# Attention head pair by head pair, with the next pair's projections made between its groups

## The edit

The groups go head pair, chunk, key tile. Norm 1 of all 16 tiles stands in front, with the projections of pair 0 (and the values of pairs 0 and 1) between its tiles. The projections of pair p+1 are issued step by step between the 36 groups of pair p, and share two PSUM banks (p_pj) with the squared norms, the bounds, the turned attention and the output projection. Norm 1 and its turned tiles move from VectorE to ScalarE, gamma and beta are put on in place by VectorE; squares and most value copies move to VectorE. Values come 256 columns at a time and without a bias matmul; the bias is added when the attention output is turned. Queries, keys of a pair and the normalised input of the whole sequence stay resident. Of the output projection 8 half tiles of 32 stay in the attention (pair 7), 24 come between the first up projections. In front and attention 32 tiles of sums of |w| are left (76 before), 64 are done by ScalarE in the MLP stage. The memory map is laid out anew. The diff, cut to its core:

```diff
+    p_pj = [ps(f"p_pj{i}", [128, 512], F32, stB) for i in range(2)]
...
-    a_jobs = []
-    for _c in range(4):
-        _u, _q = [("qk", _c, u) for u in range(8)], [("v", _c, q) for q in range(4)]
-        if _c == 0:
-            a_jobs += _u + _q
-        elif _c < 3:
-            for _i in range(4):
-                a_jobs += [_u[2 * _i]] + ([_q[_i]] if _c == 1 or _i < 3 else []) + [_u[2 * _i + 1]]
-        else:
-            a_jobs += _u[0:3] + [("v", 2, 3)] + _u[3:8]
...
-    b_groups = [(c, hp, kt) for c in range(4) for hp in range(8) for kt in range(4 * c + 3)]
...
+    b_groups = [(p, c, kt) for p in range(NPAIR) for c in range(4) for kt in range(4 * c + 3)]
...
+    jobs, jno = [], {}
+    STEPS = dict(qk=8, v=8, nm=2, bc=1, tn=1, wo=9, x2=1)
+    COST = dict(qk=1.0, v=0.5, nm=1.0, bc=0.5, tn=1.0, wo=1.0, x2=2.0)
...
+    def slot(t):
+        return -64 + 3.5 * t
+
+    def first_jobs(c):
+        out = [("qk", 0, c, 0), ("v", 0, 4 * c)] + ([("nm", c - 1)] if c else []) + [("qk", 0, c, 1), ("v", 0, 4 * c + 1)]
+        return out + ([("bc", c - 1)] if c else []) + [("v", 0, 4 * c + 2), ("v", 0, 4 * c + 3)]
...
+    def stream(p):
+        out = []
+        if p < 7:
+            for c in range(4):
+                prev = 4 * (p + 1) + c - 1
+                out += [("qk", p + 1, c, 0), ("nm", prev), ("qk", p + 1, c, 1), ("bc", prev)]
+                if p < 6:
+                    out += [("v", p // 2 + 1, 8 * (p % 2) + 2 * c + i) for i in range(2)]
+            return [(key, 0) for key in out]
+        out = [(("nm", 31), 0), (("bc", 31), 2)]
+        for t in range(4):
+            out += [(("wo", 2 * t), 6), (("wo", 2 * t + 1), 6)]
+            if t:
+                out.append((("x2", t - 1), 6))
+        return out + [(("x2", 3), 34)]
...
+    for _n, (_p, _c, _kt) in enumerate(b_groups):
...
+        if _g == 0:
+            _queue = [(_key, _s, _e) for _key, _e in stream(_p) for _s in range(STEPS[_key[0]])]
+            _total = sum(COST[_key[0]] for _key, _s, _e in _queue)
+            _w = [2.2 if _k in (0, 3, 10, 21) else 1.0 for _k in range(36)]
+            if _p == 7:
+                _w = [0.0 if _k in (3, 4, 5) else 2.2 if _k in (10, 21) else 1.0 for _k in range(34)] + [0.0, 0.0]
+            _allow = _done = 0.0
+        if _n + 2 < NG:
+            pe_order.append(("sc", _n + 2))
+        if _n:
+            pe_order.append(("va", _n - 1))
+        if _i == 2 and _u:
+            issue_whole(("tn", _u - 1), _n + 0.4)
+        _allow += _total * _w[_g] / sum(_w)
+        while _queue and _queue[0][2] <= _g and (_done + COST[_queue[0][0][0]] <= _allow + 0.51 or _g == 35):
+            _key, _s, _e = _queue.pop(0)
+            _done += COST[_key[0]]
+            if _s == 0:
+                begin(_key)
+            pe_order.append(("st", _key, _s))
+            if _s == STEPS[_key[0]] - 1:
+                after(_key, _n + 0.5 + 0.01 * len(pe_order) / 1e4)
+    pe_order.append(("va", NG - 1))
+    dve_order.append((NG - 0.05, ("cgam", 0)))
+
...
+        def pj_take(key):
+
+            j = jno[key]
+            if j >= 2:
+                pe.wait_ge(pj_rel[j % 2], j // 2)
+            return j % 2
+
+        def st_qk(key, k):
+            p, c, half = key[1:]
+            if k == 0:
+                pj_take(key)
+                if c == 0 and half == 0:
+                    pe.wait_ge(wqk_ld[p % 2], 16 * (p // 2 + 1))
+                if p == 0:
+                    pe.wait_ge(a_gam, c + 1)
+            b = jno[key] % 2
+            w0 = half * 1024 + k * 128
...
+        def st_v(key, k):
+            q, t = key[1:]
+            if k == 0:
+                pj_take(key)
+                if t == 0:
+                    pe.wait_ge(wv_ld[q % 2], 16 * (q // 2 + 1))
+                if q == 0:
+                    pe.wait_ge(a_gam, t // 4 + 1)
+            b = jno[key] % 2
+            mm = pe.matmul(p_pj[b][:, 0:256], xnt(t // 4, k)[:, t % 4 * 128:(t % 4 + 1) * 128],
+                           s_wv[q % 2][:, k * 256:(k + 1) * 256], start=(k == 0), stop=(k == 7),
+                           skip_group_check=True)
+            if k == 7:
+                mm.then_inc(pj_full[b], 1)
...
+        def st_norms(key, half):
+            b, u = jno[key] % 2, key[1]
+            if half == 0:
+                pj_take(key)
+                pe.wait_ge(a_sq, u + 1)
+                if u == 0:
+                    pe.wait_ge(k2_ld, 16 * 3)
+            mm = pe.matmul(p_pj[b][0:32, :], s_ind[:], s_sq[:, half * 512:(half + 1) * 512],
+                           start=(half == 0), stop=(half == 1), skip_group_check=True)
+            if half == 1:
+                mm.then_inc(pj_full[b], 1)
...
+        def a_rope_of(p, c, half):
+            u, b = 4 * p + c, full(("qk", p, c, half))
+            if p == 0 and half == 0:
+                v.wait_ge(a_nsin, c + 1)
+            if u and half == 0:
+                v.wait_ge(a_rope, u)
+            c0 = c * 1536 + 512 - 512 * half
+            v.scalar_tensor_tensor(s_tr[half][:].rearrange("p (a n) -> p a n", a=2),
+                                   p_pj[b][:].unsqueeze(1).to_broadcast([128, 2, 512]),
+                                   s_bqk[:, 2 * p + half:2 * p + half + 1],
+                                   s_cs[:, c0:c0 + 1024].rearrange("p (a n) -> p a n", a=2),
+                                   ALU.add, ALU.mult).then_inc(pj_rel[b], 1)
+            if half == 0:
+                return
+            for h in range(2):
+                wait_rel(("qk", p, c, h))
+            if u >= 2:
+                v.wait_ge(rp_st[u % 2], 32 * (u // 2))
+            v.tensor_add(s_rope[u % 2][:], s_tr[0][:], s_tr[1][:]).then_inc(a_rope, 1)
+            v.wait_ge(a_rope, u + 1)
+            if u:
+                full(("nm", u - 1))
+            v.tensor_mul(s_sq[:], s_rope[u % 2][:], s_rope[u % 2][:]).then_inc(a_sq, 1)
+
+        def a_v_out(q, t):
+            b = full(("v", q, t))
+            v0 = t * VW + q * 260
+            v.tensor_copy(s_v[:, v0:v0 + 260].rearrange("p (h d) -> p h d", d=65)[:, :, 0:64],
+                          p_pj[b][:, 0:256].rearrange("p (h d) -> p h d", d=64)).then_inc(pj_rel[b], 1)
+
+        def a_max(u):
+            b = full(("nm", u))
+            v.tensor_reduce(s_nmx[0:4, u:u + 1], p_pj[b][0:4, :], AX.X, ALU.max).then_inc(pj_rel[b], 1)
+
...
-            a.wait_ge(wd_ld[j % 2], 16 * (j // 2 + 1))
+                a.wait_ge(wu_red, j - 1)
+            a.dma_start(out=s_wmc[j % 2][:], in_=wtile(1 + j // 32, j % 32)).then_inc(wu_ld[j % 2], 16)
...
+        up_sums = (range(4, 32, 2), range(2, 32, 3), range(2, 14, 2), ())
...
         for c in range(4):
             if c:
                 a.wait_ge(c_w2, 4 * c)
             for ic in range(NIC):
                 n = NIC * c + ic
-                if n == 8:
-                    a.wait_ge(b_wo, 24)
-                elif n == 16:
-                    a.wait_ge(b_pv[1], len(b_groups))
-                elif n == 24:
-                    a.wait_ge(b_wo, 32)
                 a.wait_ge(c_w1, n + 1)
                 a.activation(s_h1t[:, ic * 512:(ic + 1) * 512], p_h[n % 2][:], AF.Gelu,
                              bias=s_b1c[:, ic:ic + 1]).then_inc(c_gel, 1)
-                if c == 1 and ic % 3 == 2:
-                    wd_tile(10 + ic // 3)
-            if c == 0:
-                a.wait_ge(xs_st, 16 * 12)
-                wd_load(0)
-                wd_load(1)
-                for j in range(10):
-                    wd_tile(j)
+                if ic in up_sums[c]:
+                    wu_tile(next(sums))
+            for _ in range((18, 16, 0, 0)[c]):
+                wu_tile(next(sums))
+        assert next(sums, None) is None
 
 
```

More of the change, by code:

```diff
@@ L33, in inc, with _qk_order @@
         return self.n
[L36 to L45, removed]
+def _qk_order():
+    return np.array([(j // 2) * DM + (2 * p + j % 2) * HD + half * 32 + f
+                     for p in range(NPAIR) for half in range(2) for f in range(32) for j in range(4)])
 def _host_consts():
@@ new lines, in build_program, with at, row @@
+    s_bneg = sb("a_bneg", [128, 32], F32)
+    s_rc = sb("b_rc", [128, 8], F32)
+    KB = 1024
+    R_W1, R_W2 = 0, 64 * KB
+    R_V = 128 * KB
+    R_D = R_V + NT * VW * 2
+    def at(offset, name, shape, dtype=F32):
+        with ExitStack() as st:
+            if offset:
+                sb(f"pad_{name}", [128, offset // 2], BF16, st)
+            return sb(name, shape, dtype, st)
+    def row(base, name, n, width, dtype, size):
+        return [at(base + i * size, f"{name}{i}", [128, width], dtype) for i in range(n)]
@@ L200, in build_program @@
[L200 to L204, removed]
+    stA = ExitStack()
+    ps("p_gap0", [128, 1024], F32, stA)
+    p_tx = [ps(f"p_tx{i}", [128, 1024], BF16, stA) for i in range(2)]
+    ps("p_gap1", [128, 1024], F32, stA)
+    p_tb = [ps(f"p_tb{i}", [128, 1024], BF16, stA) for i in range(2)]
@@ L401, in build_program, with mask_no @@
[L401 to L412 removed]
```

(103 more changed lines are left out.)

1381 lines of the change are left out of this document (602 added, 779 removed).

## What the kernel has to compute

```python
# layer 0, per sequence x [2048, 1024]; 16 heads of 64, inner size 4096
normed = _layer_norm(x, ln1_g, ln1_b)
qkv = (normed @ Wqkv + bqkv)                 # -> q, k, v per head
q = q * cos + _rotate_half(q) * sin
k = k * cos + _rotate_half(k) * sin
scores = einsum('bhqd,bhkd->bhqk', q, k) / sqrt(64)
attn = softmax(where(causal, -inf, scores))
x1 = x + (attn @ v) @ Wo + bo
a = x1 + gelu(_layer_norm(x1, ln2_g, ln2_b) @ W1 + b1) @ W2 + b2
x2 = _layernorm(x + a)
# then a BitNet block: activations rounded to 8 bits per row, weights to -1, 0, 1
# with scale = 1 / mean(|w|) over each whole weight
gate = silu(_bitlinear(x2, w_gate)); up = _bitlinear(x2, w_up)
out = _layernorm(x2 + _bitlinear(gate * up, w_down))
```

## Where the time went without the edit

| | before |
|---|---|
| time, median of 3 runs | 1799.83 us (1798.27 to 1842.43) |
| span of the profiled execution | 1781.0 us (cores 1769.9 to 1781.0) |
| TensorE busy | 1651.2 us, 93% |
| VectorE busy | 1047.7 us, 59% |
| ScalarE busy | 695.2 us, 39% |
| GpSimd busy | 225.4 us, 13% |
| granted TensorE clock, both dies | 0.982 |
| 128x1024 and smaller exponentials | 288, mean 1075 ns |

### Its profile

The page is one execution under the profiler, slowest core; times in us unless marked ns, Lnnn a source line. Parts: engine busy times, 40 slices in busy tenths (PEclk is TensorE's granted clock), DMA queues, the critical chain, the costliest instruction groups (busy, mean ns, idle before and its releaser), DMA issues.

```text
span 1781.0 us, 29956 instructions; the slowest of 8 cores (1769.9 to 1781.0 us)
## 1 busy us (share of the span) xinstructions
PE 1651.2 (93%) x10156; PEld 781.9 (44%) x10156; DVE 1047.7 (59%) x1702; ACT 695.2 (39%) x916; POOL 225.4 (13%) x339
## 2 busy tenths in 40 slices
PE   3799978888888999998999999999999999999997
PEld 1344433344444444443444444444444444444443
DVE  4657755766545667778878756344444444444443
ACT  3446756789989232520402202222222222222221
POOL 2000023422212111121222210000000000000000
PEclk9899989999999999999999999999999999999999
DMA  9748787654576589885775783000000011100000
GB/s 187 171 162 253 227 192 172 171 164 163 166 161 185 169 222 325 254 285 176 216 250 169 237 280 148 1 30 30 30 30 30 30 33 36 36 33 31 24 28 32
DMA packets 82166, 246.73 MB, mean 139 GB/s; under 512 B 10713, under 2 KB 27225, under 8 KB 79074
## 3 DMA queue, kind: packets, MB, share of 16 engines
q1 hardware_dynamic: 61874, 163.01, 29.5%
q0 software_dynamic: 14384, 58.73, 13.3%
q10 hardware_dynamic: 5760, 23.07, 3.8%
HBM read 216.44 MB, written 53.50 MB: 152 GB/s over the span
## 4 chain that ended last, share of the span: by engine, by line
PE 66%; DVE 12%; DMA 9%; issue 6%; ACT 4%; SPq 1%; DVEq 1%; POOL 0%; ACTq 0%; POOLq 0%
PE p_d L755 12%; PE p_g L742 12%; PE p_u L742 12%; PE p_h L649 10%; PE p_mlp L719 6%; ACT b_pt L1223 4%; PE p_ac L556 3%; PE p_st L529 2%; PE p_trd L435 2%; PE p_hj L461 2%; DMA scr_b<-a_bhml 2%; PE p_hj L479 1%; DVE a_tr L845 1%; PE p_mi L599 1%; DMA c_wst<-wgt 1%
## 5 line engine op out<-in xcount | busy, mean ns | idle before, releaser
L1223 ACT ACTIVATE b_pt<-p_st,a_bneg 128x1024 bf16<-128x1024 f32 (+1 forms) x288 | 286.8, 1075 | 51.1 <-PE p_st L529 48.6
L1097 DVE SCALAR_TENSOR_TENSOR d_h<-p_u,g_dcu,d_sg 128x512 f32<-128x512 f32 x128 | 95.9, 749 | 332.2 <-PE p_u L742 317.5
L742 PE MATMUL p_g<-d_wg,d_xqt 128*128 128x512 fp8e4 x1024 | 241.9, 379 | 3.2 <-DVE d_h L1097 1.8
L742 PE MATMUL p_u<-d_wu,d_xqt 128*128 128x512 fp8e4 x1024 | 241.9, 379 | 0.0
L649 PE MATMUL p_h<-c_xn2t,c_w1b 128*128 128x512 bf16 x1024 | 227.8, 384 | 7.2 <-DVE g_wcol L1016 7.1
L755 PE MATMUL p_d<-d_wd,d_hqt 128*128 128x512 fp8e4 x1024 | 231.1, 379 | 0.9 <-ACT d_hqt L1281 0.9
L719 PE MATMUL p_mlp<-c_w2b,c_h1t 128*128 128x512 bf16 x1024 | 225.5, 381 | 0.0
L1309 ACT ACTIVATE d_sg<-p_g,g_dcg 128x512 f32<-128x512 f32 x128 | 88.2, 689 | 310.8 <-PE p_g L742 310.8
L1255 ACT ACTIVATE c_h1t<-p_h,c_cols 128x512 bf16<-128x512 f32 x128 | 88.1, 688 | 273.6 <-PE p_h L649 269.3
L649 PEld LDWEIGHTS p_h<-c_xn2t,c_w1b 128*128 128x128 bf16 x1024 | 100.8, 99 | 129.6 <-issue 14.2
L719 PEld LDWEIGHTS p_mlp<-c_w2b,c_h1t 128*128 128x128 bf16 x1024 | 100.6, 98 | 121.8 <-issue 2.2
(11 more groups left out here) (146 smaller groups left out, 1661.4 us busy)
## 6 DMA issues: line engine op xcount, KB each, us to landing
a_wst<-wgt SPq DMA_DIRECT2D x32, 512.0 KB, 5.1
a_wst<-wut SPq DMA_DIRECT2D x32, 512.0 KB, 5.8
c_wst<-wgt SPq DMA_DIRECT2D x32, 512.0 KB, 6.2
c_wst<-wut SPq DMA_DIRECT2D x32, 512.0 KB, 5.3
c_wst<-wdt SPq DMA_DIRECT2D x32, 512.0 KB, 5.3
scr_w<-c_wq POOLq DMA_DIRECT2D x96, 128.0 KB, 5.0
c_wmc<-wdt ACTq DMA_DIRECT2D x20, 512.0 KB, 6.9
b_xt<-x SPq DMA_DIRECT2D x16, 512.0 KB, 5.1
```

The costliest lines, as they stand in the source:

```text
L742: mm = pe.matmul(p[n % 2][:], s_xqt[t % 2][:, k * 128:(k + 1) * 128], w8[:, k * INNER + oc * 512:k * INNER + (oc + 1) * 512], start=(k == ...
L1097: v.scalar_tensor_tensor(h[:, oc * 512:(oc + 1) * 512], p_u[n % 2][:], s_dcu[:, t:t + 1], s_sg[n % 2][:], ALU.mult, ALU.mult).then_inc(d_h, 1)
L1223: a.activation(s_pt[n % 4][:].rearrange("p (s q) -> p s q", s=2)[:, :, lo:512], p_st[n % 2][:].rearrange("p (s q) -> p s q", s=2)[:, :, lo ...
```

## A guess before measuring

TensorE was taken as busy mostly but bounded by others, with ScalarE filling up in attention. Idle -45, denser issue -20, value matmuls -10 and weight sums +25 gave -50 in all: 1750 us, range 1712 to 1802.

## Timing with the edit

Slower: a run takes 16.7% more time than it did.

The changed kernel takes 2093.57 us (median of 4 runs) against 1799.05 us before: the ratio is 1.167, 95% interval 1.159 to 1.174. It is 294 us slower. One run of each kernel fell in a slower state of the chip, and the ratio leaves those two out. The profiled executions stand 308 us apart (spans 2089.4 and 1781.0 us).

A forecast was written before the change was run, and what follows sets the result against it.

The forecast's parts named there:

- With about 5% lost to the two shared PSUM banks that is 22 us.: TensorE's idle time in the work after the front, expected to run densely; with the front, idle falls from 105 to 60 us.
- Denser issue should give back some 20 us.: Matmuls standing alone between attention groups cost 341 ns against 235 ns back to back; closer issue saves some 20 us.
- Dropped value-bias matmuls (32 at 235 ns) and narrower value matmuls: -10.: Value projections: leaving out 32 bias matmuls and using narrower value matmuls saves 10 us.
- at 184 GB/s about 75 us: Front: loading all of x, cosine tables and first weights, some 13.5 MB, takes about 75 us at the old front's rate.
- 38 us idle: Front: TensorE's idle time, with about 37 us of its work counted in about 75 us of loading.
- +25: MLP stage: 64 moved weight sums, 18 and 16 in a row behind two up projections, delay the next GELUs, costing 25 us.
- The other side: Attention: VectorE frees banks late and exponentials starve; stage grows 75 us, total about 1845 us; slower by over 2%: 0.12.

## Afterwards

### Why the prediction was wrong

The forecast was 1750 us, faster by 50 us; measured were 2093.57 us, slower by 294.

**Main cause.** TensorE takes its work in a fixed order and stands still whenever an item of VectorE, which has a fixed order of its own, comes too late. Of the 308 us by which the profiled executions differ, 214 are idle time of TensorE; front and attention together grew by 154 us, the MLP stage by 148.

The largest part that a run showed lies in the attention. There the projections of the next head pair, the squared norms, the softmax bounds and the turned attention all go through two shared PSUM banks, and each bank comes free only when VectorE gets to it. The attention went from 334 to 572 us, against 84 us gained in front of it. TensorE's busy time in the two stages together rose by only 42 us, its idle time by 112. In the attention 109 of its 120 us of idle time are waits for a bank or for a mask, and the mask often stands behind a bound in GpSimd's order. With the norms and bounds of seven pairs left out, 29 us of TensorE's busy time, the attention was 121 us shorter. With all work kept, and only the value projections put between those short jobs, it was 46 us shorter.

**"With about 5% lost to the two shared PSUM banks that is 22 us."** This is the step that failed first. 120 of 572 us are idle, 21%. Throughput had been counted, not turnaround. VectorE is busy for less than half of the stage. But a norm is a job of two matmuls and a bound one of a single step, and such a job keeps TensorE busy for only 0.4 to 0.6 us before the next job asks for the bank of the job ahead of it, while the rotation that frees that bank takes 1.28 us and may stand behind others. In one case of the trace a read of 0.15 us came 3.6 us after its matmul, behind a rotation, a sum and the squares.

**"Denser issue should give back some 20 us."** The sign was wrong, for two reasons. The query and key projections, which had run in long rows, now stood between groups themselves: 512 of their matmuls held TensorE for 122.9 us before and for 167.9 us after, 240 and 328 ns each. With norms and bounds left out and the clock back at 0.93 they still took 290 ns each in the attention. The other reason is the clock. With the stops of TensorE its clock went down: 0.97 before and 0.85 after in the attention, and back at 0.91 with the value projections put between the short jobs and 0.93 without norms and bounds, where the stops were fewer. Busy time there fell by 32 us with no work taken away by that change of order alone. The Trainium skill describes such a case in "TensorE: Matmul & The Clock Gate", section "A second HAM failure mode: psum-queue depth-cycling": in a matmul kernel that cycles through PSUM banks, TensorE idles briefly between groups of matmuls, often enough that its clock goes back and forth between its two levels. The trace agrees: TensorE stood still for 1.23 us until 252.06 us and for 1.39 us until 254.50 us, both times for one of the two banks, and the clock went from 1.00 (248 to 252 us) to 0.66, 0.50 and 0.56 in the next three windows of 4 us.

**"Dropped value-bias matmuls (32 at 235 ns) and narrower value matmuls: -10."** TensorE's busy time for the values rose instead, from 76 us with the bias matmuls to 105 us without them. At the better order, clock 0.91, the value matmuls of the attention took 60.5 us in place of 80.6, so part of the rise is clock.

**Front: "at 184 GB/s about 75 us", about 37 of them TensorE's work, "38 us idle".** Measured: 163 us at 90 GB/s, 67 busy at a clock of 0.72, 96 idle. The front is no load problem but a circle of statistics, power, norm, turning and rotation over four engines, each in a fixed order against the projections of the first head pair. With norm 1 one tile ahead of the projections in that order the first exponential came at 125.0 us, 38 us earlier, from the same work and loads.

**64 weight sums moved into the MLP stage, "+25".** The direction was right, the size too small, and late GELUs are only part of it: without the sums the stage was 42 us shorter, but TensorE's waits for GELUs had been 16 us. The interval of 4.4 us between two sums, taken from the kernel before, held for most of the burst of 18:

```profile
887.21 1.06 ACT L1235 ACTIVATE c_wmc<-c_wmc 128x1024 f32<-128x1024 f32 x1 [0.61 <-DMA c_wmc<-wut]
...
901.78 1.06 ACT L1235 ACTIVATE c_wmc<-c_wmc 128x1024 f32<-128x1024 f32 x1 [13.42 <-DMA c_wmc<-wut]
...
912.15 1.06 ACT L1235 ACTIVATE c_wmc<-c_wmc 128x1024 f32<-128x1024 f32 x1 [9.23 <-DMA c_wmc<-wut]
...
977.72 1.06 ACT L1235 ACTIVATE c_wmc<-c_wmc 128x1024 f32<-128x1024 f32 x1 [2.89 <-DMA c_wmc<-wut]
```

(the first three and the last of them; columns start us, duration us). The 17 intervals took 90.5 us, 5.3 each. The first two of them are 14.6 and 10.4 us, waits for the loads of the sums, and the other fifteen 4.4 us each. In those 25 us the core's DMA engines were busy throughout (a share of 1.01), and TensorE waited for weights of the down projection too.

**Not in the sum at all.** The MLP stage grew by 148 us. Some 34 are output projections moved out of the attention (16 halves of 9 matmuls at 235 ns), which only change place. TensorE's idle time there went from 10 to 106 us, of which these rows hold 104 (who waits, what for, us in all, times, longest):

```profile
PE p_mlp L682 <- DVE g_hm L1001: 44.1, 2, 25.9
PE p_pj L582 <- DVE b_x L930: 19.7, 9, 8.7
PE p_mlp L740 <- DMA c_w2b<-w: 16.5, 3, 9.6
PE p_h L695 <- ACT c_h1t L1253: 15.5, 2, 12.9
PE p_h L695 <- DVEq L962: 8.6, 2, 5.4
```

44 us are two waits for partial sums of |w| that VectorE makes late, 20 us waits for VectorE to add x to an output projection and so free its bank, 17 us waits for the last weights of the down projection, 16 us waits for GELUs, which ScalarE makes among and behind the sums, 9 us waits for VectorE's normalised input. So 72 us of the stage's idle time are items that VectorE brings late. Moving such an item alone gave little: with the sums left out and the partial sum first in VectorE's order the stage still took 580 us, 9 less than with the sums alone left out, and 24 us of waiting turned up at the start of the down projection.

**The other side.** The strongest way to a slower kernel had been named in mechanism: VectorE lets go of the banks too late, TensorE waits in order, exponentials starve (ScalarE waited 251 us for scores, 51 before). It was priced at 75 us for the stage and a total of 1845; the stage grew by 238. The total does not follow from the price either: 75 us on top of 1800 would be 1875.

**What stays open.** With the norms, bounds and sums left out and all the orders moved at once the kernel took 1860.48 us, and its span was still 78 us longer than that of the kernel before. In that run's front TensorE is still idle for about half of the time. Its attention is idle for at most 81 of 452 us (61 of some 3850 matmul records are missing there), and its MLP stage takes 78 us more than before, of which 34 are moved work. The waits for rotations and VectorE's ternary work are in the rows, but no run took either away alone. Nor is it shown why VectorE is late in the MLP stage. The changed order puts all its 96 ternary tiles behind the output projections in the first up projection: the first of them starts 156 us into the stage, 22 us in the kernel before, and they keep VectorE busy for 209 us. It also stood idle for 56 us ahead of those tiles (31 before), most of it for loads of weights. Either can be the reason, and no run moved the tiles forward. Nor was a third bank tried: scores and attention sums hold the other six.

### What to carry to other kernels

Before work is put into the gaps of an engine that takes its instructions in order, ask of each job how soon the next but one wants its buffer (two jobs later, with two buffers), and what stands ahead of the read that frees it on the other engine; a busy share of 45% on that engine says nothing about it. Short jobs between long ones undo double buffering: one or two matmuls do not hide a read of 1.28 us. An edit that takes one wait away need not give its time back: the wait of 46 us for a partial sum was worth 9. And where the clock follows the stops, their price is more than the idle time: of the 46 us that the better order of the value projections gave here, 32 came as shorter busy time of the same matmuls.

### What the runs showed of the hardware

A large GpSimd operation made a VectorE operation three times as long. In the changed kernel (lines, busy us and mean ns):

```profile
L941 DVE TENSOR_SCALAR b_xn<-b_x,g_mv 128x1024 bf16<-128x1024 f32 x16 | 43.1, 2695 | 12.0 <-POOL g_mv L1549 12.0
...
L1554 POOL TENSOR_TENSOR b_xt<-b_xt,b_x 128x1024 f32<-128x1024 f32 x16 | 37.5, 2344 | 0.0
```

With that sum of x rows on VectorE instead, the same normalisation in the run with all the edits (the first row is the sum):

```profile
L943 DVE TENSOR_TENSOR b_xt<-b_xt,b_x 128x1024 f32<-128x1024 f32 x16 | 19.5, 1216 | 0.0
...
L947 DVE TENSOR_SCALAR b_xn<-b_x,g_mv 128x1024 bf16<-128x1024 f32 x16 | 13.8, 861 | 7.6 <-POOL g_mv L1545 7.6
```

2.70 us became 0.86 us. In the timeline of the changed kernel GpSimd's add ran from 759.02 to 761.36 and VectorE's normalisation from 759.22 to 761.91: it began beside the add and ended 0.55 us behind it. All 16 took 2.68 to 2.76 us. So VectorE doing both (1.22 + 0.86 = 2.08 us) is quicker than the normalisation alone beside GpSimd. The Trainium skill states the rule in "SBUF — State Buffer", section "Who interferes with whom": the port pair that VectorE and GpSimd share is an exclusive lock for a whole instruction, not a split of bandwidth. The traces agree in the main: VectorE did not end before the add was over. That it ended 0.55 us behind the add, and not the 0.86 us that it takes alone, no run explains.
